# New queue order in two cross attentions, normalisation moved behind the gelu in one expert layer, low weight halves by TensorE in the first routing

### Which function is being tuned?

```python
# cross attention of a layer, per sequence of 128 tokens, 16 heads of 16
q, k, v = query @ Wq + bq, key @ Wk + bk, value @ Wv + bv
attn = softmax(q @ k.T / sqrt(16));  ctx = attn @ v
x = layernorm(x + ctx @ Wo + bo)

# expert layer 0: top 4 of 8 experts per token (256 -> 1024 -> 256)
topk_weights, topk_indices = top_k(softmax(x @ router_w), 4)
x = layernorm(x + sum_k w_k * (gelu(x @ up_w[e_k]) @ down_w[e_k]))

# expert layer 1: one expert per token (256 -> 512 -> 256)
x = layernorm(x + w * (gelu(x @ W1[e]) @ W2[e]))
```

### Which lines change?

In the cross attentions each engine's step list is rewritten, with one more pair in flight (the tail of a pair runs up to three steps later). The masking of q's high heads and the application of the layer norm go from VectorE to ScalarE; x is stored by DMA rather than by ScalarE. VectorE's two maxima of a round are separated by other work, and TensorE issues all scores of a round ahead of the projections and values. In the first routing the low halves are formed by TensorE (identity times raw, minus identity times hi, in PSUM) and copied out by ScalarE; only five experts' weights are cut there, and those of the last three experts during the first tiles of expert layer 0, by ScalarE and VectorE. In the expert layers ScalarE applies the norm of the tile before behind the gelu of the tile after, and VectorE forms the shift behind the low halves of the hidden layer.

```diff
@@ cross_attention, gpsimd
             def step(p, k, u, before, more):
+                if before:
+                    prob_lo(pool, p - 1, 3, low_odd)
+                v_lo(p, u)
+                if more:
+                    ct_lo(p + 1, 1 - u)
                 if more:
                     after(pool, q_low, 2 * p + 4)
+                if before >= 2:
+                    tail_shift(pool, mem, tl, p - 2)
+                if more:
+                    split_q(p + 1, 1 - u)
                 prob_lo(pool, p, 1, low_odd)
...
@@ cross_attention, scalar
+            def split_q(p, u, heads):
+                after(act, q_high, 2 * p + 2)
+                for h in heads:
+                    act.activation(q_heads[u].hi[:, h, :, :], q_cut.hi[:], ACT.Copy,
+                                   scale=mem.half_mask[:, h:h + 1]).then_inc(heads_high, 1)
...
             def step(p, k, u, before, more):
+                if before:
+                    exp(p - 1, 3)
+                v_hi(p, u)
+                if before >= 3:
+                    tail_xT_high(act, mem, tl, p - 3, MT[:])
                 if more:
                     q_hi(p + 1)
                 exp(p, 0)
                 if before >= 2:
-                    tail_copy_x(act, mem, tl, p - 2)
-                    tail_xT_high(act, mem, tl, p - 2, MT[:])
+                    tail_apply_act(act, tl, p - 2)
...
@@ cross_attention, vector
             def step(p, k, u, before, more):
-                maximum(p, 0)
+                maximum(p, 0, 0)
                 if before >= 2:
-                    tail_apply(dve, tl, p - 2, tl.r, tl.x_stored)
+                    residual(p - 2, u)
+                maximum(p, 0, 1)
+                if before >= 2:
+                    tail_stats(dve, tl, p - 2, tl.r)
+                if before >= 3:
+                    tail_xT_low(dve, mem, tl, p - 3, MT[:])
+                maximum(p, 1, 0)
                 if more:
                     split_q(p + 1, 1 - u)
...
@@ cross_attention, tensor
             def step(p, k, u, before, more):
-                both_scores(p, 0, u)
+                all_scores(p, 0, u)
+                if before:
+                    values(p - 1, 2, 1 - u)
+                if before >= 3:
+                    turn_x(p - 3)
                 if more:
                     proj_q(p + 1)
                 subtract_maximum(p, 0)
+                all_scores(p, 1, u)
                 if before:
                     values(p - 1, 3, 1 - u)
...
@@ router
+        def rest_of(pe, n):
+            cut, source, e, blocks, size = jobs[n]
+            pe.wait_ge(cut_high, n + 1)
+            after(pe, rest_read, n - 1)
+            for h in range(2):
+                bank = REST[(2 * n + h) % 4]
+                pe.matmul(bank, mem.ident, half(n, blocks_of_raw(n), h), start=True, stop=False)
+                last = pe.matmul(bank, minus[:], half(n, cut.hi[:, e, blocks, :], h), start=False, stop=True)
+            last.then_inc(rest_done, 1)
...
         def _(pool):
-            for n in range(len(jobs)):
-                cut_lo(pool, n)
+            if not on_tensor:
+                for n in range(len(jobs)):
+                    cut_lo(pool, n)
...
@@ top_experts
-    def tensor(pe):
+    def tensor(pe, piece):
+        pieces = 4 * (E - LATE)
+        first = 8
+        for n in range(first):
+            piece(n)
         pe.wait_ge(chosen_done, 1)
         count_rows(pe, mem, chosen, BEFORE, TILES).then_inc(counted, 1)
-        table.tensor(pe)
+        groups = table.count // GROUP
+        share = [first + (pieces - first) * g // groups for g in range(groups + 1)]
+        table.tensor(pe, lambda g: [piece(n) for n in range(share[g], share[g + 1])])
...
@@ sorted_experts, sync: pieces of the last three experts; tensor, scalar, vector
+            for n, (cut, source, e, blocks, size) in enumerate(late):
+                after(sp, late_low, n + 1 - LR)
+                sp.dma_start(late_raw(n), source[:, blocks, e, :]).then_inc(raw_loaded[n % LR], 16)
...
+                if isinstance(s, int) and s == 3 and late:
+                    pe.wait_ge(late_low, len(late))
...
+                if more >= 1:
+                    h_hi(s + 1, (u + 1) % RING)
                 if out_rows is not None and not first:
                     apply(s - 1, (u - 1) % RING)
-                if more >= 1:
-                    h_hi(s + 1, (u + 1) % RING)
...
-                if out_rows is not None and not first:
-                    shifts(s - 1, (u - 1) % RING)
                 if more >= 2:
                     take_gate(s + 2, (u + 2) % RING)
                     x_lo(s + 2, (u + 2) % RING)
                 if more >= 1:
                     h_lo(s + 1, (u + 1) % RING)
+                if out_rows is not None and not first:
+                    shifts(s - 1, (u - 1) % RING)
```

More of the change, by code:

```diff
@@ L65, in over_pairs_deep, with over_pairs_late @@
     step(NP - 1, NP // 2 - 1, 1, 2, 0)
+def over_pairs_late(eng, step):
+    for p in range(4):
+        step(p, p // 2, p % 2, p, 2)
+    with eng.Fori(0, (NP - 6) // 2) as i:
+        step(2 * i + 4, i + 2, 0, 3, 2)
+        step(2 * i + 5, i + 2, 1, 3, 2)
+    step(NP - 2, NP // 2 - 1, 0, 3, 1)
+    step(NP - 1, NP // 2 - 1, 1, 3, 0)
 def pair_tokens(p):
@@ L844, in step @@
                     load(p + 2, k + 1, u)
+                if before >= 2:
+                    tail_send_x(sp, mem, tl, p - 2)
             for dst, src in ((b_q, bq), (b_k, bk), (b_v, bv.to_broadcast([P, D])), (b_o, bo.to_broadcast([P, D]))):
@@ L853, in _ @@
             load(1, 0, 1)
-            over_pairs_deep(sp, step)
+            over_pairs_late(sp, step)
+            tail_send_x(sp, mem, tl, NP - 2)
+            tail_send_x(sp, mem, tl, NP - 1)
+            sp.wait_ge(tl.x_stored, 16 * NP)
         def prob_lo(eng, p, n, done):
@@ L881, in step @@
             def step(p, k, u, before, more):
+                if before:
[3 more added lines that the diff above has]
+                    ct_lo(p + 1, 1 - u)
                 if more:
                     after(pool, q_low, 2 * p + 4)
-                prob_lo(pool, p, 1, low_odd)
+                if before >= 2:
+                    tail_shift(pool, mem, tl, p - 2)
                 if more:
                     split_q(p + 1, 1 - u)
[L887 to L895, removed]
+                prob_lo(pool, p, 1, low_odd)
+                after(pool, tl.r_done, p - 1)
+                add_bias(p, u)
             for u in range(2):
@@ L905, in _ @@
             split_q(0, 0)
-            v_lo(0, 0)
             w.low(pool, WO)
-            ct_lo(1, 1)
             pool.wait_ge(bias_loaded, 16 * 4)
-            add_bias(0, 0)
-            over_pairs_deep(pool, step)
-            tail_rstd(pool, mem, tl, NP - 1)
+            over_pairs_late(pool, step)
+            prob_lo(pool, NP - 1, 3, low_odd)
+            tail_shift(pool, mem, tl, NP - 2)
+            tail_shift(pool, mem, tl, NP - 1)
         @block.scalar
@@ L922, in q_hi @@
                 after(act, q_done, p + 1)
-                after(act, heads_high, p)
+                after(act, heads_high, HG * p)
+                after(act, q_low, 2 * p)
                 for m in range(DB):
@@ L953, in step @@
                 if before >= 2:
-                    tail_copy_x(act, mem, tl, p - 2)
-                    tail_xT_high(act, mem, tl, p - 2, MT[:])
+                    tail_apply_act(act, tl, p - 2)
+                if more:
+                    k_hi(p + 1, 1 - u)
                 exp(p, 1)
                 if more:
-                    k_hi(p + 1, 1 - u)
+                    split_q(p + 1, 1 - u, (0, 1))
                 if before:
@@ L961, in step @@
                 exp(p, 2)
-                exp(p, 3)
                 if more:
-                    v_hi(p + 1, 1 - u)
+                    split_q(p + 1, 1 - u, (2, 3))
                 if more >= 2:
@@ L972, in _ @@
             q_hi(0)
+            split_q(0, 0, range(HG))
             w.high(act, WV)
             k_hi(0, 0)
-            v_hi(0, 0)
             w.high(act, WO)
             ct_hi(1, 0, 1)
-            over_pairs_deep(act, step)
-            tail_copy_x(act, mem, tl, NP - 2)
+            over_pairs_late(act, step)
+            exp(NP - 1, 3)
+            tail_xT_high(act, mem, tl, NP - 3, MT[:])
+            tail_apply_act(act, tl, NP - 2)
+            ctxT_hi(NP - 1)
             tail_xT_high(act, mem, tl, NP - 2, MT[:])
-            ctxT_hi(NP - 1)
-            tail_copy_x(act, mem, tl, NP - 1)
+            tail_apply_act(act, tl, NP - 1)
             tail_xT_high(act, mem, tl, NP - 1, MT[:])
@@ L986, in _, with maximum @@
         def _(dve):
[L987 to L991, removed]
+            def maximum(p, n, a):
+                after(dve, a_done, 2 * (4 * p + n) + a + 1)
+                dve.tensor_reduce(neg_max[n % 2][:, 4 * a:4 * a + 4], A[:], AX.X, ALU.max, negate=True)\
+                    .then_inc(max_done, 1)
             def split_q(p, u):
@@ L998, in split_q @@
```

(141 more changed lines are left out.)

### Where does the old version spend its time?

How to read it: one execution, slowest core, us unless ns; L and a number is a source line. 1 busy time by engine, 2 the same in 40 slices (tenths; PEclk the granted TensorE clock), 3 DMA queues, 4 the chain that set the end, 5 groups by cost and what they waited for, 6 DMA issues and landing times. The chain is left out here.

```text
span 2694.3 us, 60801 instructions
## 1 busy us (share of the span) xinstructions
PE 1991.6 (74%) x21300; PEld 1616.6 (60%) x21301; DVE 1712.0 (64%) x3064; ACT 1201.4 (45%) x2008; POOL 1305.5 (48%) x1172
## 2 busy tenths in 40 slices
PE   6877748787730399999999999567668788601785
PEld 4555535665520299999999999456546566401674
DVE  5999947888859744433444433466648888677554
ACT  4666625555523144444444444344335555320353
POOL 5777734545438245554555554321145544350574
PEclk8899959989855599999999999779879988755898
DMA  2111010000037123332223332300010000070220
GB/s 69 38 40 39 32 51 9 12 12 12 5 110 253 31 41 50 49 51 48 47 48 49 50 51 48 67 26 0 0 40 13 12 12 8 21 232 0 66 69 24
DMA packets 98853, 123.54 MB, mean 46 GB/s; under 512 B 10877, under 2 KB 87296, under 8 KB 98753
## 3 DMA queue, kind: packets, MB, share of 16 engines
q0 software_dynamic: 31680, 48.25, 9.9%
q1 hardware_dynamic: 58272, 64.75, 7.7%
q10 hardware_dynamic: 8800, 9.18, 1.0%
HBM read 77.56 MB, written 42.21 MB: 44 GB/s over the span
## 5 line engine op out<-in xcount | busy, mean ns | idle before, releaser
L1714 POOL DMA_INDIRECT x_kept<-L_y,L_token x142 | 251.2, 1769 | 354.1 <-DVE L_gate L1829 168.1
L1823 DVE TENSOR_TENSOR L_hT_lo<-L_h,L_hT_hi 128x512 f16<-128x512 f32 x330 | 228.6, 693 | 226.5 <-ACT L_hT_hi L1789 226.5
L244 PE MATMUL L_YB<-L_down_hi,L_hT_hi 128*128 x1320 | 360.8, 273 | 15.5 <-DVE L_r L1848 14.1
L244 PE MATMUL L_HB<-L_xT_hi,L_up_hi 128*128 128x256 f16 x1320 | 361.8, 274 | 11.0 <-DVE L_xT_lo L1817 11.0
L245 PE MATMUL L_HB<-L_xT_lo,L_up_hi 128*128 128x256 f16 x1320 | 361.6, 274 | 0.0
L246 PE MATMUL L_HB<-L_xT_hi,L_up_lo 128*128 128x256 f16 x1320 | 361.6, 274 | 0.0
L245 PE MATMUL L_YB<-L_down_lo,L_hT_hi 128*128 x1320 | 360.6, 273 | 0.0
L246 PE MATMUL L_YB<-L_down_hi,L_hT_lo 128*128 x1320 | 360.5, 273 | 0.0
L1684 POOL DMA_INDIRECT L_rows<-gated_rows,L_token x188 | 188.4, 1002 | 187.1 <-SPq L1622 130.5
L1779 ACT ACTIVATE L_xT_hi<-L_XB 128x512 f16<-128x512 f32 x94 | 56.4, 600 | 469.9 <-PE L_XB L1733 323.4
L1788 ACT ACTIVATE L_h<-L_HB 128x512 f32<-128x512 f32 x330 | 196.5, 596 | 99.9 <-PE L_HB L246 90.5
(11 more groups left out here) (451 smaller groups left out, 6245.4 us busy)
## 6 DMA issues: line engine op xcount, KB each, us to landing
gated_rows<-L_x ACTq DMA_DIRECT2D x2, 4224.0 KB, 17.2
x_kept<-L_x SPq DMA_DIRECT2D x2, 4096.0 KB, 14.6
r_raw<-in_L_ffn_up_w SPq DMA_DIRECT2D x16, 512.0 KB, 4.1
r_raw<-in_L_ffn_down_w SPq DMA_DIRECT2D x16, 512.0 KB, 4.0
r_raw<-in_L_ffn_W SPq DMA_DIRECT2D x16, 512.0 KB, 4.1
ga_xt<-in_xT SPq DMA_DIRECT2D x16, 256.0 KB, 2.9
ga_xb<-in_x SPq DMA_DIRECT2D x16, 256.0 KB, 2.8
L_x<-ga_xn SPq DMA_DIRECT2D x16, 256.0 KB, 2.5
```

The lines of the kernel that those rows point to most:

```text
L244: pe.matmul(out, s_hi, m_hi, start=start, stop=False)
L1714: pool.indirect_dma_start(x_rows, token(s, t), y[s % RING][:, t, :], None, compute_op=ALU.add).then_inc(added, 16)
L1823: dve.tensor_tensor(hT[u % 2].lo[:, 2 * g:2 * g + 2, :], h32[g % 2][:], high, ALU.subtract)\
```

### How fast was the old version?

| what | value |
|---|---|
| median of 3 runs | 2693.53 us |
| profiled execution, its own time | 2696.06 us |
| its span in the profile | 2694.3 us |
| busy over the span: PE, DVE, ACT, POOL | 1991.6, 1712.0, 1201.4, 1305.5 us |
| first routing, 770 to 930 us: PE, DVE, ACT, POOL busy | 26.60, 133.43, 35.56, 79.95 us, PE clock 0.50 |
| expert layer 0, 930 to 1770 us: PE, DVE, ACT busy | 796.04, 350.09, 371.58 us |
| second L1x stretch, 2020 to 2320 us: PE, DVE, ACT busy | 238.73, 247.37, 159.06 us |

### Did it help?

The kernel now needs 7.1% less time.

The changed kernel took 2500.06 us (median of 4 runs, 2499.61 to 2506.13), against 2693.49 us for the kernel before: a ratio of 0.9289 (95% interval 0.9273 to 0.9306), 193 us less. The forecast was 2562 us with a range from 2505 to 2620.

What follows compares the result with a forecast made beforehand. The prediction took TensorE to bound the cross attentions at 19.2 us a pair and VectorE's chain to set the first routing's end; gains of 91 + 26 + 15 = 132 us gave 2562 us, range 2505 to 2620.

Steps and rivals of the forecast that it cites:

- the forecast had 91: Both cross attentions: 3.1 us over 32 pairs is 99 us, less about 4 for each of two longer drains.
- VectorE's shorter list: Cross attentions: norm's application (2.9 us) and masking (2.1) leave VectorE, which falls to about 13 us; TensorE becomes the bound.
- The price of a pair: Cross attentions: a pair was to fall from 22.3 us to 19.2, saving 3.1 us over 32 pairs.
- TensorE's share of a pair: Cross attentions: 17.3 us of a pair's 22.3 us is TensorE's, taken as the bound after the change.
- Two longer drains: Cross attentions: about 4 us lost for each of two longer drains, taken off the 99 us gain.
- The first routing and expert layer 0: Some 50 us regained from GpSimd's slowing of VectorE, less about 18 and about 6, leaving 26 us.
- TensorE's pieces: First routing: eight pieces ahead of the row count, and pieces between the table's groups, hold VectorE's chain up by about 18 us.
- The late weights: Expert layer 0: the late experts' loads delay the first gathers and tiles by about 6 us.
- Expert layer 1, 15 us forecast: Expert layer 1: of TensorE's waits of 14.1 and 11.0 us for VectorE, 15 of the 25 us are regained.

### Why was the prediction wrong?

The forecast was faster, 2562 us; measured were 2500.06, just outside the range that began at 2505. The main cause of the measured outcome is the new order of the queues in the two cross attentions. These two stages gave 144.5 of the 190 us between the two traces (a pair of sequences went from 22.32 to 18.15 us), where the forecast had 91; with the masking of q's heads and the norm's application put back on VectorE, the new order still kept 123 of the 144.5.

*What was said to free the cross attention.* The forecast named VectorE's shorter list: masking and the norm's application leave it, so TensorE becomes the bound. This step failed. With that work moved to ScalarE but the old order kept, a pair took 22.50 us, no less than before; VectorE's freed time turned into waiting for scores (67.9 us in 13 pairs against 30.5) and for ScalarE (22.6 us), while TensorE waited for the maxima as long as before (28.3 and 28.0 us). With the new order and that work left on VectorE a pair took 18.74 us, and the kernel 2517.95 us. The order does it: the coarse scores, from which VectorE takes the maximum, share one bank of TensorE's output memory, so TensorE cannot write the second half of a round until VectorE has read the first, and the two took turns (VectorE waited for scores four times a pair: 30.5 us in 52 waits of 13 pairs). Now each has other work in between. With the two maxima of a round put next to each other again, and the work between them behind the second, the kernel took 2591.53 us, 91 us more than the changed one. The offload is worth some 18 us on top of the order, where it takes VectorE, 93% busy without it, off the limit; without the order, as it was placed here, it gave nothing. x was stored by DMA in both of these kernels, so the store does not explain the difference. How much TensorE's own list gives by itself was not tried.

The Trainium skill, "Perfetto Trace Analysis", section "Optimizing Scalar/DVE Operations", says that offloading some work to ScalarE may make sense if VectorE is saturated. The traces agree: at 93% busy, in the new order, the offload took 18 us off the kernel; at 83%, in the old order, where VectorE waited for scores four times a pair, it took nothing off the pair.

*The price of a pair: 19.2 us forecast, 18.15 measured.* The forecast took TensorE's share of a pair, 17.3 us, as the bound; a pair of 19.2 us leaves 1.9 for waits. The share was mis-sized. It came out of a stretch with a mean clock of 0.89, which reaches past the last pair into the drain; in 13 pairs alone it was 17.83 us at 0.93. At full clock the same pair had cost 16.84 us in the kernel before, in pairs where the clock was whole, against 19.11 at 0.85. In the changed kernel, with the waiting down from 4.48 to 1.71 us a pair, the clock stayed at 1.00 in all 13 pairs, and the share fell to 16.45. The forecast was argued from a mean over two levels of the clock, 1.2 and 2.4 GHz, and left out what the filled waits give back. Waits of 1.3 us put back twice a pair, with the rest as changed, made the clock fall again in seven of 13 pairs (0.92) and TensorE's same work grow by 0.7 us a pair on average. The Trainium skill, "TensorE: Matmul & The Clock Gate", Part 1, says that the throttled state is the default and that activity releases it; by that rule, the traces agree: 0.93 with 20% of a pair waiting, 1.00 with 9%. The amount of waiting alone does not settle it: with the two maxima next to each other nine of 13 pairs kept 1.00 at some 4 us of waiting each.

*Two longer drains, 4 us each.* They did not come. From the last scores of the first cross attention to the next stage it took 23.1 us before and 21.9 after. What that cross attention takes beyond its 16 pairs fell from 390.5 - 16 x 22.32 = 33 us to 318.5 - 16 x 18.15 = 28 us. This and the price of a pair make 52 of the 53 us by which the forecast of 91 fell short: 32 x 1.05 = 34, and 2 x (4 + 5) = 18.

*The first routing and expert layer 0, 26 us net forecast, 22 measured.* The mechanism was right, and its sizes nearly: VectorE's busy time fell by 53 us (133.60 to 80.15), for which I had some 50, since GpSimd no longer cuts weights beside it; TensorE's pieces hold the row count up by 12.5 us, where I had 18 for that and the table (TensorE itself waits 10.0 us for the first weights that ScalarE has cut); the stage became 35.1 us shorter, where I had 32. The late weights were under-priced: expert layer 0 became 13.0 us longer, not 6. TensorE has waits there that it did not have before, 6.0 us behind VectorE, which was cutting late weights just then, and 1.8 us for gathered rows; and it was busy 5.3 us longer with the same matmuls (776.12 to 781.45), at a clock of 0.98 against 0.99. The Trainium skill, "SBUF — State Buffer", section "SBUF: two separate sides", describes a port pair that GpSimd and VectorE, in its two-port modes among others, lock for a whole instruction. Whether these instructions run in such a mode no run here shows; what the traces show is that eight of them took 11.34 us beside GpSimd's cutting and 2.18 without it.

*Expert layer 1, 15 us forecast, 27 measured.* A mis-sized term: I took 15 of the 25 us that TensorE waited for VectorE as regained. 19.7 us of them went (25.1 to 5.4), and a part came that the forecast had at nothing: TensorE's busy time for the same tiles fell from 129.78 to 123.16 us; a part of that is the clock, 0.69 in the last 5.5 us of these tiles before and 1.00 after, and the rest stays open. With the old order of shift and application put back in this layer alone, both waits returned (14.9 and 11.2 us), the busy time was 129.97 us again, and the kernel took 2530.00 us, 30 more; so the order is worth all of it.

### What carries over to other kernels?

Two engines that were each busy some 80% and waited for each other across one buffer were not helped here by shortening one's list; ask first whether they take turns, and give each of them other work between filling and emptying that buffer. Before pricing an engine's share, look whether its clock was whole in the stretch that the share is taken from, and price the change at full clock if it fills the waits. A chain that runs through three engines once per tile belongs behind the work that the next tile waits for, not ahead of it.

### What was not expected of the hardware?

The granted clock fell in a stretch where no wait of TensorE was longer than 1.4 us. Of the 13 pairs of the kernel before, five ran at 1.00, with some 16.83 us of work in 21.66, four at 0.92 and four at 0.85. With waits of 1.3 us for a small DMA put back twice a pair, 16.43 us of work in 19.6 us of a pair went with a whole clock, and the next pair had 0.92. With the masking and the norm's application back on VectorE, 213.61 us of work in 243.58 (2.3 us of waiting a pair), it stayed at 1.00 through 13 pairs. With the two maxima of a round next to each other a pair waited longer, 16.86 us of work in 20.78, and yet nine of 13 pairs had 1.00. So the sum of the waiting in a pair does not tell the clock by itself, and what else decides is open.
